# Graph network: border tiles held in on-chip slots, and the first gathers of the collecting pass issued from the scattering pass

## The edit

The collecting pass walks 49 groups instead of 52. When a quad has been multiplied, ScalarE copies each of its tiles to a slot of `last_rows`, in the place of `x1`; the slot is the tile's block if the tile is the last of its block, and a spare slot 49 if not. The 48 border tiles on the `dst` side are then summed from these slots at the end (`border`, `border_sums`), without another gather or product. On the `src` side the 48 tiles become 12 quads that are interleaved with the main groups, one in every three from group 4 on (`far_...`). ScalarE copies the edge attributes of a quad to a bank of PSUM, from which VectorE multiplies. The gathers of groups 0 and 1 are issued at the end of the scattering pass, for which `got_rows` takes space that the residual input had used. Two tables of slot numbers are made in earlier passes (`last_of_blocks`, and a few lines like its end).

```diff
 def phase_scatter(nc, m):
+                pool.wait_ge(m.x1_out, 32)
+                for g in range(2):
+                    gather_rows(nc, m, g)
                 for k in range(2):
                     for q in range(QUADS):
                         pool.wait_ge(put[k][q], 16 * QUAD * ((ALLG + 1 - k) // 2))
...
 def phase_collect(nc, m):
...
             def _(pool):
-                pool.wait_ge(m.x1_out, 32)
-                for g in range(ALLG):
...
+                for g in range(2, GROUPS):
+                    def ready(q):
+                        pool.wait_ge(tot_d, QUADS * (g - 2) + q + 1)
+                        pool.wait_ge(kept, QUAD * (QUADS * (g - 2) + q + 1))
+
+                    gather_rows(nc, m, g, ready)
...
             def _(act):
+                def keep(n, u, block):
+
+                    if n or u:
+                        act.wait_ge(kept, QUAD * n + u)
+                    row = last_rows[:, bass.ds(block, 1), :].rearrange("p b f -> p (b f)")
+                    nc.scalar.copy(row, got_rows[:, n // QUADS % 2, QUAD * (n % QUADS) + u, :]).then_inc(kept, 1)
+
+                act.wait_ge(link_sem, 1)
+                for g in range(GROUPS):
                     k = g % 2
+                    landed(act, ea_in, g)
                     for q in range(QUADS):
                         n = QUADS * g + q
+                        if n:
+                            act.wait_ge(fwd_ready, n)
+                        nc.scalar.copy(ea_bank, quad_of(ea[:, k, :, :], q)).then_inc(ea_ready, 1)
+                        if n:
+                            slots = windows(nc, act, m.etab, 0, n - 1, top=BLOCKS)
...
+                        for u in range(QUAD):
+                            if n:
+                                keep(n - 1, u, slots[u])
+                            s = QUAD * q + u
                             last = nc.scalar.activation(OS[:, k, s, :], iota, ACT.Abs, bias=nrel[:, k, s:s + 1])
                         last.then_inc(abs_done, 1)
...
             def _(dve):
...
+                def border_sums(r):
+
+                    n = MAIN + r
+                    into = windows(nc, dve, m.wtab, GROUPS, r)
+                    dve.wait_ge(tot_d, n + 1)
+                    for u in range(QUAD):
+                        dve.wait_ge(added_d, QUAD * n + u - 1)
+                        add((m.acc1, m.acc2)[u % 2], into[u], bank[n % 3], u, added_d)
...
                     for q in range(QUADS):
...
+                        dve.wait_ge(ea_ready, QUADS * g + q + 1)
+                        dve.wait_ge(got[k][q], 16 * QUAD * (g // 2 + 1))
+                        part = quad_of(got_rows[:, k, :, :], q)
+                        v.tensor_tensor(part, part, ea_bank, ALU.mult).then_inc(fwd_ready, 1)
                         if g or q:
                             sums(QUADS * g + q - 1)
+                        if q == 0 and g and far_of(g - 1) is not None:
+                            far_sums(far_of(g - 1))
...
-                sums(QUADS * ALLG - 1)
+                sums(MAIN - 1)
+                dve.wait_ge(added_s, QUAD * (MAIN + FAR))
+                hot(GROUPS + 1)
+                for r in range(FAR):
+                    border_sums(r)
+                    if r == QUADS - 1:
+                        hot(GROUPS + 2)
+                dve.wait_ge(added_d, QUAD * (MAIN + FAR))
```

More of the change, by code:

```diff
@@ L168, in rows_at, with windows @@
     return a[bass.ds(g, 1), :, bass.ds(c, 1), :].rearrange("a p b f -> (a p b) f")
-def windows(nc, engine, table, g, q):
+def windows(nc, engine, table, g, q, top=BLOCKS - 1):
     word = engine.value_load(table[0:1, bass.ds(QUADS * g + q, 1)], min_val=0, max_val=WORD ** QUAD - 1)
-    return [nc.s_assert_within(engine.snap((word >> u * WORD_BITS) & (WORD - 1)), 0, BLOCKS - 1,
+    return [nc.s_assert_within(engine.snap((word >> u * WORD_BITS) & (WORD - 1)), 0, top,
                                skip_runtime_bounds_check_because="each field is a block of nodes") for u in range(QUAD)]
@@ L671, in phase_attend @@
         trow, above_l = sb("trow", [P, TILES]), sb("above_l", [P, P])
-        cntp, cumx, base_p, no = (sb(n, [P, BLOCKS]) for n in ("cntp", "cumx", "base_p", "zero_p"))
+        cntp, cumx, base_p = (sb(n, [P, BLOCKS]) for n in ("cntp", "cumx", "base_p"))
         start_c, cnt_s, so_far = sb("start_c", [P, 1]), sb("cnt_s", [P, 1]), sb("so_far", [P, 1])
@@ L902, in count_buckets @@
                         link(v.tensor_scalar(m.posn[:, :], blk[:, :], float(n), 0.0, ALU.is_equal, ALU.add, accum_out=cntp[:, n:n + 1]))
-                    link(v.tensor_tensor_scan(cumx[:, :], cntp[:, :], no[:, :], 0.0, ALU.add, ALU.add))
+                    link(v.tensor_tensor_scan(cumx[:, :], cntp[:, :], zero_bank.to_broadcast([P, BLOCKS]), 0.0, ALU.add, ALU.add))
                     v.tensor_tensor(cumx[:, :], cumx[:, :], cntp[:, :], ALU.subtract).then_inc(places_ready, 1)
@@ L938, in bucket_tables, with last_of_blocks @@
                     link(v.tensor_scalar(hit[:, 0, :], blk[:, :], 0.0, None, ALU.is_equal))
+                def last_of_blocks():
+                    base, same = m.baseB[0:1, 0:TILES], m.posn[0:1, :]
+                    in_order = lambda a: a[:, 0:FULL * CHUNKS].rearrange("p (d j c) -> p d j c", j=DG, c=CHUNKS)
+                    b4, s4 = in_order(base), in_order(same)
+                    v.tensor_tensor(s4[:, :, 0:DG - 1, :], b4[:, :, 0:DG - 1, :], b4[:, :, 1:DG, :], ALU.is_equal)
+                    v.tensor_tensor(s4[:, :, DG - 1, 0:CHUNKS - 1], b4[:, :, DG - 1, 0:CHUNKS - 1], b4[:, :, 0, 1:CHUNKS], ALU.is_equal)
+                    firsts = base.rearrange("p (d t) -> p d t", t=CHUNKS)[:, DG:TILES // CHUNKS:DG, 0]
+                    v.tensor_tensor(s4[:, :, DG - 1, CHUNKS - 1], b4[:, :, DG - 1, CHUNKS - 1], firsts, ALU.is_equal)
+                    v.memset(same[:, TILES - 1:TILES], 0.0)
+                    link(v.tensor_tensor(same[:, FULL * CHUNKS:TILES - 1], base[:, FULL * CHUNKS:TILES - 1], base[:, FULL * CHUNKS + 1:TILES], ALU.is_equal))
+                    link(v.scalar_tensor_tensor(same, same, float(BLOCKS * P), base, ALU.mult, ALU.max))
+                    link(v.tensor_scalar(same, same, 1.0 / P, None, ALU.mult))
+                    bv, words = same.rearrange("p (w u) -> p u w", u=QUAD), word_s[:, 0:TILES // QUAD]
+                    link(v.tensor_copy(words, bv[:, QUAD - 1, :]))
+                    for u in range(QUAD - 2, -1, -1):
+                        link(v.scalar_tensor_tensor(words, words, float(WORD), bv[:, u, :], ALU.mult, ALU.add))
+                    link(v.tensor_copy(m.etab[:, :], words))
                 def rank_scan(n, half):
@@ L977, in far_places @@
                     v.tensor_copy(m.srcR[:, :], far_ends[:, 1, :]).then_inc(nrel_ready, 1)
+                    dve.wait_ge(nrel_ready, 2)
+                    link(v.tensor_scalar(far_ends[0:1, 0, :], far_ends[0:1, 0, :], 7, None, ALU.arith_shift_right))
+                    link(v.tensor_copy(crow_s[0:1, 0, :], far_ends[0:1, 0, :]))
+                    bv, words = crow_s[0:1, 0, :].rearrange("p (w u) -> p u w", u=QUAD), word_s[:, 0:RES // QUAD]
+                    link(v.tensor_copy(words, bv[:, QUAD - 1, :]))
+                    for u in range(QUAD - 2, -1, -1):
+                        link(v.scalar_tensor_tensor(words, words, float(WORD), bv[:, u, :], ALU.mult, ALU.add))
+                    link(v.tensor_copy(m.btab[:, :], words))
                 def prepare(b):
@@ L1433, in tile_rows, with gather_rows @@
     return a.rearrange("(t p) f -> t p f", p=P)[bass.ds(tile, 1)].rearrange("a p f -> (a p) f")
+def gather_rows(nc, m, g, ready=None):
+    k = g % 2
+    for q in range(QUADS):
+        if ready:
+            ready(q)
+        for s in range(QUAD * q, QUAD * (q + 1)):
+            at = bass.IndirectOffsetOnAxis(ap=m.src_idx[:, G * g + s:G * g + s + 1], axis=0)
+            nc.gpsimd.indirect_dma_start(m.got_rows[:, k, s, :], None, m.X1, at).then_inc(m.got[2 * QUADS + QUADS * k + q], 16)
 def phase_scatter(nc, m):
@@ L1457, in phase_scatter @@
         S = NODE_STEP
-        e, add = sb("e", [P, 2, S, FEAT]), sb("add", [P, BLOCKS, FEAT])
+        e = sb("e", [P, 2, S, FEAT])
+        add = m.share[:, :].rearrange("p (b f) -> p b f", b=BLOCKS)
         rec = sb("rec", [P, S, HEADS])
@@ L1703, in phase_collect @@
         sem = lambda name: ctx.enter_context(nc.semaphore(name))
-        ea, got_rows = sb("ea_c", [P, 2, G, FEAT]), sb("got_rows", [P, 2, G, FEAT])
+        ea, got_rows = sb("ea_c", [P, 2, G, FEAT]), m.got_rows
         srow = sb("srow", [P, 3, G, SW])
         O, OS = sb("O_c", [P, 2, G, P]), sb("OS_c", [P, 2, G, P])
-        rel, nrel = sb("rel_c", [P, 2, G]), sb("nrel_c", [P, 2, G])
+        beyond = m.share[:, 2 * G * FEAT:]
+        far_OS = beyond[:, 0:QUAD * P].rearrange("p (s e) -> p s e", s=QUAD)
+        far_srow = beyond[:, QUAD * P:QUAD * (P + SW)].rearrange("p (s e) -> p s e", s=QUAD)
```

(180 more changed lines are left out.)

12 lines of the change are left out of this document (7 added, 5 removed).

## What the kernel has to compute

```python
x = layernorm(x + gat(x, edge_attr_16, W_node, W_edge, attn_vec, src, dst))
rij, rji = x[src] * edge_attr_128, x[dst] * edge_attr_128
x = layernorm(x + segment_sum(rij, dst) + segment_sum(rji, src))
```

## Baseline

| of the profiled execution | |
|---|---|
| its time, its span | 3488.87 us, 3487.1 us |
| collecting pass, first VectorE instruction to the start of the second norm | 2365.84 to 3451.03 us |
| GpSimd busy | 2432.5 us (70%) |
| VectorE busy | 1953.6 us (56%) |
| TensorE busy | 1851.6 us (53%) |
| ScalarE busy | 1019.4 us (29%) |
| one-hot `O` of a group, in VectorE | 2.29 us |

### Its profile

How to read it: one execution, slowest core, us unless ns; L and a number is a source line. 1 busy time by engine, 2 the same in 40 slices (tenths; PEclk the granted TensorE clock), 3 DMA queues, 4 the chain that set the end, 5 groups by cost and what they waited for, 6 DMA issues and landing times. The chain is left out here.

```text
span 3487.1 us, 50807 instructions
## 1 busy us (share of the span) xinstructions
PE 1851.6 (53%) x9969; PEld 1711.1 (49%) x9969; DVE 1953.6 (56%) x4919; ACT 1019.4 (29%) x2893; POOL 2432.5 (70%) x2511
## 2 busy tenths in 40 slices
PE   3387777777777814333333333324565555555552
PEld 3277677776777814232333332223455545555542
DVE  6867777777777583222222222216666666766666
ACT  1244445444554630000000000003333333333331
POOL 2777777767777117777777777777777777777772
PEclk8566766767776756665665666656777777776786
DMA  4333333333333148565665556656655665566553
GB/s 117 63 77 71 74 67 72 69 66 69 69 70 61 22 98 202 159 179 156 161 171 158 160 169 161 150 112 175 169 154 155 165 168 155 155 170 165 154 140 84
DMA packets 693465, 436.94 MB, mean 125 GB/s; under 512 B 187156, under 2 KB 651310, under 8 KB 693166
## 3 DMA queue, kind: packets, MB, share of 16 engines
q1 hardware_dynamic: 610578, 258.30, 31.6%
q0 software_dynamic: 79872, 173.96, 18.5%
q10 hardware_dynamic: 2716, 1.37, 0.1%
HBM read 355.41 MB, written 77.99 MB: 124 GB/s over the span
## 5 line engine op out<-in xcount | busy, mean ns | idle before, releaser
L1548 POOL DMA_INDIRECT rows_by_src<-cross,idx_s x784 | 750.8, 958 | 293.3 <-issue 285.7
L798 POOL DMA_INDIRECT ring<-h_rows,src_idx x784 | 755.9, 964 | 270.2 <-issue 235.5
L1775 POOL DMA_INDIRECT got_rows<-x_rows,src_idx x784 | 765.6, 976 | 244.5 <-issue 234.3
L1686 PE MATMUL bank<-acc_odd,OT_s 128*128 x1664 | 360.7, 392 | 698.1 <-DVE OT_s L1656 546.4
L1686 PEld LDWEIGHTS bank<-acc_odd,OT_s 128*128 128x128 f32 x1664 | 322.2, 275 | 737.1 <-issue 724.4
L1868 PE MATMUL bank<-got_rows,O_c 128*128 128x128 f32 x1664 | 343.6, 371 | 499.9 <-DVE got_rows L1843 478.0
L1833 DVE TENSOR_TENSOR acc<-acc,bank 128x128 f32 x1664 | 464.3, 288 | 178.6 <-issue 115.8
L1868 PEld LDWEIGHTS bank<-got_rows,O_c 128*128 128x128 f32 x1664 | 298.7, 269 | 540.5 <-DVE got_rows L1843 473.6
L1661 DVE TENSOR_TENSOR cross<-ea_s,bank 128x512 f32<-128x512 f32 x208 | 143.1, 688 | 721.0 <-DMA rows_by_src<-cross,idx_s 649.9
L1787 ACT ACTIVATE OS_c<-const,nrel_c 128x128 f32<-128x128 f32 x832 | 263.3, 387 | 709.8 <-DVE nrel_c L1806 709.8
L1234 PE MATMUL bank<-ring,O_b 128*128 128x136 f32 x1664 | 346.2, 367 | 91.5 <-DVE ring L1127 82.1
(11 more groups left out here) (279 smaller groups left out, 2225.5 us busy)
## 6 DMA issues: line engine op xcount, KB each, us to landing
srow<-rows_by_src SPq DMA_DIRECT2D x98, 576.0 KB
dstR<-in_dst SPq DMA_DIRECT2D x98, 512.0 KB, 9.3
ea_s<-in_ea SPq DMA_DIRECT2D x98, 512.0 KB, 12.0
ea_c<-in_ea SPq DMA_DIRECT2D x98, 512.0 KB
ring<-h_rows,src_idx POOLq DMA_INDIRECT x784
rows_by_src<-cross,idx_s POOLq DMA_INDIRECT x784, 3.2
got_rows<-x_rows,src_idx POOLq DMA_INDIRECT x784
ef<-in_ea SPq DMA_DIRECT2D x49, 128.0 KB
```

Of the source, the lines that this page charges most:

```text
L798: nc.gpsimd.indirect_dma_start(ring[:, x % RING, s, :], None, m.H, bass.IndirectOffsetOnAxis(ap=at, axis=0)).then_inc(rows_in[x % RING], 16)
L1548: p.indirect_dma_start(m.S, bass.IndirectOffsetOnAxis(ap=at, axis=0), cross[:, k, s, :], None).then_inc(put[k][q], 16)
L1686: last = nc.tensor.matmul(bank[q][:, u * P:(u + 1) * P], OT[:, k, QUAD * q + u, :], m.x1[:, bass.ds(blocks[u], 1), :].rearrange("p b f -> ...
L1775: nc.gpsimd.indirect_dma_start(got_rows[:, k, s, :], None, m.X1, bass.IndirectOffsetOnAxis(ap=at, axis=0)).then_inc(got[k][q], 16)
```

## Measured

Change in run time: -1.6%.

The changed kernel takes 3431.88 us (median of 4 runs, 3419.43 to 3434.09) against 3486.93 us before: a ratio of 0.9838, 95% interval 0.9818 to 0.9859, 55 us less. The profiled execution has a span of 3430.4 us.

What follows compares the result with a forecast made beforehand. GpSimd's indirect gathers, 1.28 us each, were taken to set the pace. From 3486.7 us, less 46 for gathers ending earlier, plus 17 at the end and 2 for tables, rounded to 3459 us; range 3430 to 3500.

Steps and rivals of the forecast that it cites:

- The remaining 752 gathers at 1.28 us: Collecting pass: GpSimd's gathers after the early ones would end near 3385 instead of 3431.2 us, 46 us earlier.
- the 48 gathers that are gone: Collecting pass: dropping the border tiles' gathers would take 61 us off GpSimd's queue.
- The idle GpSimd behind the early gathers: Start of the collecting pass: after 32 gathers issued early, GpSimd would wait about 22 us for its next gather.
- The end: Last gather to second norm: the border's adds would make this 37 us instead of 19.9, 17 us more.
- ScalarE: Collecting pass: its work per quad would be 4.5 us or a little more, and must stay under 5.1 us.
- the way to a slower kernel: Collecting pass: copies, semaphores and the single PSUM buffer hold a quad at 5.4 us, about 3530 us; slower had chance 0.21.
- The tables: Earlier passes: making the new slot tables may add some 2 us.

## Review

### Why the prediction was wrong in size

It forecast 3459 us (its terms add up to 3459.7), 28 us less; the measured 3431.88 us is twice that gain, 55 us. The direction, the engine that sets the pace and most terms held; one term was mis-sized.

The term that failed: "The remaining 752 gathers at 1.28 us". That took the pace of the old trace as fixed, though the change altered what made it. The gathers came 1.248 us apart, 0.03 us less, which is 24 us over 752 of them, nearly all of the 27 us by which the forecast was too high. The cause is the operand of VectorE's product. Before, it read the gathered rows and the edge attributes from SBUF; a gather that began while such a product ran was held back (84 of 114 took over 1.0 us, and none of 606 others), and the mean of all was 0.974 us. With the attributes in PSUM none was held back, and the mean was 0.944 us. The changed kernel with only that operand put back into SBUF, the copy still made and waited for, had gathers of 0.985 us and took 3453.55 us, 21 us more than the changed kernel by its ratio. The kernel before with only the copy to PSUM added had gathers of 0.944 us and took 3462.84 us beside 3489.0 us for the kernel before on the same chip, 26 us less. The prediction counted the copy to PSUM as 0.6 us of work for ScalarE and nothing else. The row that it rested on, 0.974 us, is a mean over gathers of 0.94 us and of up to 1.47 us, and the prediction did not ask what ran beside the long ones. The Trainium skill, page "SBUF — State Buffer", section "Who interferes with whom", says that a VectorE instruction with two SBUF inputs contends with a GpSimd instruction that reads SBUF, and that one with at most one such input, outside the two-port modes, does not. For the product and the gathers, which take their row numbers from SBUF, the traces agree: 84 long gathers of 114 with two inputs in SBUF, none of 104 with one in PSUM.

The main cause of the measured 55 us is still what was forecast, the 48 gathers that are gone: 48 times 1.28 us is 61 us of the engine that sets the pace, and the longer end takes back 17 us. The kernel with the border slots alone, without the early gathers and with the product from SBUF, took 3440.37 us beside 3489.0 us, 49 us less; its pass was 38.5 us shorter in the one trace.

The other steps, one by one:

- The idle GpSimd behind the early gathers was put at 22 us and took 24.78. That the early gathers cost more than they give is shown: the changed kernel with these 32 gathers back in the collecting pass took 3419.47 us, 13 us less by the ratios, and its pass was 14.5 us shorter; with the product from SBUF in both, the same step took the time from 3453.55 to 3440.37 us. Before the change only 5.86 us lay between the two passes on GpSimd, so there was little idle time to fill; the early gathers moved the start of the other engines to the end of 40 us of gathers.
- The end was put at 37 us from the last gather to the second norm, and took 36.7, against 19.9 before.
- ScalarE was put at 4.5 us or a little more for a quad, below GpSimd's 5.1. Between 2425 and 3355 us it was busy 4.1 us a quad, the far tiles included. Its copy to PSUM still waited 214 us for VectorE there, so it did not hold the pass, and the way to a slower kernel, a quad of 5.4 us, did not come.
- The tables were put at 2 us more. The work up to the last scatter was 3.8 us shorter in this trace, within the 13 us by which kernels with the same code differ there, so nothing of the 2 us can be shown. The last norm was 2.5 us shorter; the cause stays open.

### What to carry to other kernels

Where an engine sets the pace by many short instructions, look at the spread of one row's durations before taking its mean as given: long ones that coincide with an instruction of another engine are a term that a change can remove. Moving one of VectorE's two SBUF operands to PSUM can be worth the copy if GpSimd issues gathers beside it and the engine that copies has time. Moving work of the engine that sets the pace ahead of a meeting point of all engines can fill only the time that the engine loses there, here 5.86 us of idle time and 2.9 us in the first gather behind it, and can cost more (24.78 us here), if the others start only behind that work.

### What the runs showed of the hardware that was not expected

How long a gather is held back follows one line. In all 84 gathers of the kernel before that took over 1.0 us beside a product, the time over 0.94 us was what was left of the product when the gather began, less 0.11 to 0.14 us: the gather at 2607.42 us had 0.50 us of product ahead of it and took 0.37 us more. One reading, which no run tests, is that it needs the thing that the product holds about 0.12 us after it begins. Of the gathers that were already under way when a product began, 134 of 720, none took over 1.0 us.

It also goes the other way. Seven gathers of the kernel before began within 0.03 us of a product's start. One took 1.47 us; six kept their 0.94 us, and there the product took 0.72 to 0.75 us, where all other products of the pass took 0.68 or 0.69. So the one that comes first holds the other back, and the gather does so only for a moment: a product that began in the midst of a gather was not longer.

The first gather of the pass, beside VectorE's copy into the accumulator, comes near the line of the long gathers. From the kernel before, that pair and one of the six:

```profile
2366.04 3.42 DVE L1797 COPY acc<-acc_odd 128x6272 f32<-128x6272 f32 x1
2366.49 3.83 POOL L1775 DMA_INDIRECT got_rows<-x_rows,src_idx  x1 [5.86 <-POOLq L1483]
...
2571.18 0.75 DVE L1843 TENSOR_TENSOR got_rows<-got_rows,ea_c 128x512 f32<-128x512 f32 x1
2571.21 0.94 POOL L1775 DMA_INDIRECT got_rows<-x_rows,src_idx  x1 [0.30 <-issue]
```

2.97 us of the copy were left when the gather began, and it took 3.83 us, 2.89 us more than 0.94, which is what was left less 0.08 us. The copy has one input in SBUF, so two inputs there are not the only case in which a gather is held back.
